# Four graph attention layers on one core: longer row transfers issued at other places, and a rearranged contraction in layer 2

## The chip, the core and the metric

The kernel runs on one core of a Trainium2 chip, in one launch. The metric is the device time in microseconds (us) of that core; the median of three runs stands for a kernel. The core has TensorE (PE, matmuls from SBUF into PSUM), VectorE (DVE), ScalarE (ACT), GpSimd (POOL) and SyncE (SP, which here only issues DMAs). An engine works through its own instructions in order and waits on semaphores for the others. A DMA is issued by an engine's queue and carried by 16 DMA engines shared by all queues. All arithmetic is in fp32.

## The reference, cut to what matters

Four layers, each x = x + layer(relu(layernorm(x))), on 4096 nodes with 256 features and one 4096 x 4096 adjacency matrix (0 or 1, about 0.8% ones). Layer 0 is attention with one head, layer 1 two attentions in a row with four heads, layer 3 one with four heads and a projection. Layer 2 has eight heads of 32 and a bias for each pair of nodes:

```python
h = (x @ W.T).reshape(n, H, D)                      # H = 8, D = 32
logits = leaky_relu(e_l[:, None, :] + e_r[None, :, :], 0.2)
curv_pair = abs(curv_feats[:, None, :] - curv_feats[None, :, :])   # 6 features
logits = logits + gate * einsum('ijf,hf->ijh', curv_pair, Wc)
logits = where((adj > 0)[:, :, None], logits, -1e9)
attn = softmax(logits, axis=1)
out = einsum('ijh,jhd->ihd', attn, h)
```

## The kernel before, in words

**Phases.** For each attention there is a phase `prepare` (L68) and a phase `attend` (L464, layers 0, 1, 3) or `attend_pairwise` (L834, layer 2), with a barrier between phases. `prepare` normalises x, projects it (L262), computes for each node a factor as row i and one as column j, and writes to DRAM the values (`aux`, 128 nodes per block), the row factors (`irow`, and `raw_row` in layer 3) and, in layer 2, `brow` and `krow`.

**attend.** Tiles of IT = 1024 rows i; inside, 32 blocks of 128 j. SyncE loads the adjacency block and the values (L528, L530). ScalarE loads the row factors of a tile, spread over all partitions, with one DMA per head in pieces of 512 bytes (`rows_in`, L536; tiles 0 and 1 at the start, L579, tile it + 2 after a tile's end, L601). VectorE makes the weights (L651), TensorE contracts them with the values (L767, two heads side by side; L778 for one head) and sums them (L745, four abreast, 32 columns of the array each). In layer 3 ScalarE also casts the adjacency (L555) and computes signs (L558) from the raw rows, which VectorE joins (L644). In layer 1 ScalarE and GpSimd also write `less_1`, the adjacency less 1, for layer 2.

**attend_pairwise.** Eight tiles of IT2 = 512 rows i; inside, 32 steps, one for each block of 128 j, in groups of TJ = 4. A step consists of:
- the differences of the curvature features, relu(cj - ci), for two blocks at once (a slot `e` of `diff`, 32 groups g of 16 rows i each). VectorE makes 10 of 16 in a half (L1055), ScalarE 6 (`ON_ACT`, L980). The other rows of `diff` hold the edges (`less_1`, L925), the column factors (`krow`, L928) and ones (L910), which SyncE loads in `slot_in`.
- the bias (L1159): 32 matmuls into PSUM in four chunks of eight, two records each in the trace. PSUM holds two chunks.
- the exponential of a chunk, on ScalarE (L989), into `w[:, k % 2]`, which lies in the space of x.
- the weights (L1074): VectorE takes eight heads of 128 x 512, with differences for a later slot in between.
- the contraction (L1176): eight matmuls of 512 columns, 33 rows of output each (32 values and the sum of the weights), two heads side by side, from a ring of four `aux` tiles (L934).

TensorE's order is bias(n + 1), contract(n). At the end of a tile ScalarE (L1018) and VectorE (L1082) copy the sums out, TensorE turns them (L1190), VectorE divides (L1094 to L1098) and adds them to x rows read back from DRAM (L947, L1105 to L1108), and GpSimd writes these (L961). SyncE waits for that write (L946) before it goes on with the slots of t = 1; ScalarE issues the eight row loads of the next tile ahead of its step k = 1 (L1021). The constants (L897 to L909) are loaded at the start of the block. At its end x is read back in one DMA (L953).

## Time and profile before

| | us |
|---|---|
| three runs | 6561.47, 6562.44, 6567.26 |
| median | 6562.44 |
| profiled execution, its own time | 6559.96 |
| profiled execution, span | 6558.3 |
| TensorE busy | 5777.0 (88%) |
| VectorE busy | 4855.4 (74%) |
| ScalarE busy | 2790.8 (43%) |
| mean granted clock of TensorE | 0.946 of full speed (2.4 GHz) |

The span runs from the first to the last instruction; the time has a few us around it. Matmuls overlap, so a group's time per record is its start-to-start distance, not the duration of one. "Idle before" is the time in which the engine stood still just before the instruction, with what ended it. PEld is the loading of weights, which overlaps the matmuls.

### The profile page before, as it was taken

To read this page: it belongs to the slowest core of one execution; us is meant where nothing else is said; L and a number is where in the kernel's file an instruction comes from. 1 tells how busy PE (TensorE), PEld (TensorE's weight loads), DVE (VectorE), ACT (ScalarE), POOL (GpSimd) and SP (SyncE) were. 2 spreads that over 40 slices of the span, in tenths; PEclk is the share of its full clock that TensorE was granted. 3 is DMA by queue.
4 is the path that set the end of the run, shared out by engine and by line. 5 is a ranking of instruction groups with operands and counts; after the bars stand their busy time and mean duration, and the time that the engine had idled before them with its cause. 6 is when DMAs were issued, how large, how long until landed. Compare 5 with 4: busy or idle time off the path is not lost. (4 is left out here: it accounts for less than half of the span.)

```text
span 6558.3 us, 101524 instructions
## 1 busy us (share of the span) xinstructions
PE 5777.0 (88%) x35603; PEld 3121.2 (48%) x35603; DVE 4855.4 (74%) x7410; ACT 2790.8 (43%) x4335; POOL 25.9 (0%) x50
## 2 busy tenths in 40 slices
PE   5998699995999965999999998999989997589898
PEld 3444122222222234767767676776767675222222
DVE  6766788875888865776767676777767775589897
ACT  2002011112111133555555555555555553478786
POOL 0000000000000000000000000000000000000000
PEclk8999899997999987999999999999999998799999
DMA  4552655544665535333343434334333332433333
GB/s 141 187 180 75 221 199 205 199 179 138 211 216 206 183 109 81 51 60 51 51 59 46 64 47 63 47 54 57 50 61 49 50 49 49 129 123 100 116 101 102
DMA packets 486731, 714.08 MB, mean 109 GB/s; under 512 B 36545, under 2 KB 411169, under 8 KB 478241
## 3 DMA queue, kind: packets, MB, share of 16 engines
q1 hardware_dynamic: 379850, 587.75, 36.8%
q10 hardware_dynamic: 100928, 52.44, 3.1%
q0 software_dynamic: 5760, 71.31, 2.8%
q8 instruction: 123, 2.02, 0.1%
q14 instruction: 70, 0.57, 0.0%
HBM read 609.70 MB, written 101.81 MB: 108 GB/s over the span
## 5 line engine op out<-in xcount | busy, mean ns | idle before, releaser
L1074 DVE SCALAR_TENSOR_TENSOR x<-l_att_rowf,j_part,x 128x512 f32<-128x512 f32 x2048 | 1520.7, 743 | 792.5 <-ACT x L989 792.5
L1159 PE MATMUL ps<-l_att_coef,l_att_diff 121*128 121x128 f32 x16384 | 1930.5, 279 | 176.2 <-DMA l_att_diff<-krow 72.1
L1159 PEld LDWEIGHTS ps<-l_att_coef,l_att_diff 121*128 121x128 f32 x16384 | 1881.4, 195 | 386.9 <-issue 354.6
L989 ACT ACTIVATE x<-ps 128x1024 f32<-128x1024 f32 x1024 | 1048.5, 1024 | 1274.9 <-PE ps L1159 1232.6
L1176 PE MATMUL ps<-x,l_att_aux 128*33 128x512 f32 x4096 | 928.9, 595 | 0.3 <-DVE x L1074 0.3
L1055 DVE TENSOR_SCALAR l_att_diff<-l_att_cj,l_att_ci 96x256 f32 (+1 forms) x2560 | 839.4, 345 | 0.0
L980 ACT ACTIVATE l_att_diff<-l_att_cj,l_att_nci 96x256 f32 (+1 forms) x1536 | 711.5, 496 | 38.8 <-issue 38.8
L651 DVE SCALAR_TENSOR_TENSOR l1a_att_w<-l1a_att_rowf,j_part,l1a_att_adj 128x1024 f32<-128x1024 f32 x512 | 622.0, 1280 | 104.1 <-PE ps L745 52.7
L651 DVE SCALAR_TENSOR_TENSOR l1b_att_w<-l1b_att_rowf,j_part,l1b_att_adj 128x1024 f32<-128x1024 f32 x512 | 622.1, 1280 | 101.6 <-PE ps L745 51.6
L767 PE MATMUL ps<-l_att_w,l_att_aux 128*64 128x512 f32 x2048 | 501.7, 614 | 165.5 <-DVE l_att_w L651 162.7
L651 DVE SCALAR_TENSOR_TENSOR l_att_w<-l_att_rowf,j_part,l_att_edges 128x1024 f32<-128x1024 f32 x512 | 623.7, 1280 | 16.2 <-DVE l_att_edges L644 10.8
L558 ACT ACTIVATE l_att_edges<-l_att_raw,j_part 128x1024 int8<-128x1024 f32 x512 | 547.9, 1151 | 96.6 <-DVE l_att_w L651 96.6
L767 PE MATMUL ps<-l1b_att_w,l1b_att_aux 128*64 128x512 f32 x2048 | 480.1, 610 | 77.6 <-DVE l1b_att_w L651 74.9
L767 PE MATMUL ps<-l1a_att_w,l1a_att_aux 128*64 128x512 f32 x2048 | 480.0, 609 | 72.0 <-DVE l1a_att_w L651 69.3
L778 PE MATMUL ps<-l_att_w,l_att_aux 128*128 128x512 f32 x1024 | 445.1, 595 | 31.3 <-DVE l_att_w L651 28.6
L1176 PEld LDWEIGHTS ps<-x,l_att_aux 128*33 128x33 f32 x4096 | 217.7, 110 | 511.0 <-issue 393.9
L767 PEld LDWEIGHTS ps<-l_att_w,l_att_aux 128*64 128x64 f32 x2048 | 127.8, 138 | 530.7 <-DVE l_att_w L651 368.6
L767 PEld LDWEIGHTS ps<-l1b_att_w,l1b_att_aux 128*64 128x64 f32 x2048 | 137.6, 139 | 407.8 <-issue 223.3
L767 PEld LDWEIGHTS ps<-l1a_att_w,l1a_att_aux 128*64 128x64 f32 x2048 | 137.2, 139 | 401.9 <-issue 223.2
L778 PEld LDWEIGHTS ps<-l_att_w,l_att_aux 128*128 128x128 f32 x1024 | 194.3, 191 | 273.5 <-issue 236.3
L549 ACT ACTIVATE l1b_att_arows<-l1b_att_arows 128x4096 f32<-128x4096 int32 x16 | 57.9, 3616 | 449.6 <-DMA l1b_att_arows<-adj_dram 404.2
L549 ACT ACTIVATE l1a_att_arows<-l1a_att_arows 128x4096 f32<-128x4096 int32 x16 | 57.9, 3616 | 449.1 <-DMA l1a_att_arows<-adj_dram 403.7
(227 smaller groups left out, 3099.3 us busy)
## 6 DMA issues: line engine op xcount, KB each, us to landing
l_att_adj<-adj_t_dram SPq DMA_DIRECT2D x256, 512.0 KB, 3.4
l1a_att_adj<-adj_t_dram SPq DMA_DIRECT2D x128, 512.0 KB, 3.5
l1b_att_adj<-adj_t_dram SPq DMA_DIRECT2D x128, 512.0 KB, 3.6
l_att_diff<-less SPq DMA_DIRECT2D x128, 512.0 KB
l_att_aux<-aux SPq DMA_DIRECT2D x256, 132.0 KB, 5.7
l1a_att_arows<-adj_dram SPq DMA_DIRECT2D x16, 2048.0 KB, 9.4
less<-l1a_att_arows POOLq DMA_DIRECT2D x16, 2048.0 KB, 7.8
l1b_att_arows<-adj_dram SPq DMA_DIRECT2D x16, 2048.0 KB, 9.4
```

Source lines behind the costliest of these rows:

```text
L549: act.add(arows[:].bitcast(F32), arows[:], -1.0).then_inc(s_rc, 1)
L558: act.activation(edges[:, k % 2, h, :], raw[:, it % 2, h, :], ACT.Sign, bias=raw_fj[:, bass.ds(t * UN + k, 1), h]).then_inc(s_sign, 1)
L651: dve.scalar_tensor_tensor(w[:, (k * nh + h) % 8, :], rowf[:, it % 2, h, :], knee[:, bass.ds(t * UN + k, 1), h], edge[:, h, :] if nonzero ...
L767: pe.matmul(ps[64 * e:64 * e + 64, 2 * pair + c, :], a[:, 64 * h:64 * h + 64], w[:, (k * nh + h) % 8, c * BANK:(c + 1) * BANK], start=star ...
L778: ins = pe.matmul(ps[:, 2 * half + c, :], a[:, half * P:(half + 1) * P], w[:, k, c * BANK:(c + 1) * BANK], start=start, stop=False, skip_g ...
L980: ins = act.activation(diff[0:KD, e, g, :], columns, ACT.Relu, bias=nci[:, col:col + 1])
L989: act.activation(w[:, k % 2, :, c * P:(c + 1) * P].rearrange("p h (g i) -> p g h i", i=R), ps[:, 2 * (c % 2):2 * (c % 2) + 2, :].rearrange ...
L1055: ins = dve.tensor_scalar(diff[0:KD, e, g, :], columns, ci[:, col:col + 1], 0.0, ALU.subtract, ALU.max)
L1074: dve.scalar_tensor_tensor(rows, rowf[:, it % 2, h, :], knee[:, bass.ds(t * TJ + k, 1), h], rows, ALU.max, ALU.mult).then_inc(s_w, 1)
L1159: ins = pe.matmul(ps[:, 2 * (c % 2) + g // 4, col:col + P], diff[0:KM, e, c * CG + g, (k % 2) * P:(k % 2 + 1) * P], coef[:, it % 2, c * CG ...
L1176: ins = pe.matmul(ps[64 * e:64 * e + d + 1, OUT + p, :], aux[:, k, (d + 1) * h:(d + 1) * (h + 1)], w[:, k % 2, h, :], start=start, stop=Fa ...
```

## The change

In all layers the row factors lie in DRAM as [head, node], so a tile's rows of all heads come in one DMA with pieces of 4 KB (2 KB in layer 2, one DMA per head). In `attend` the load of tile 1 is issued later. In layer 2 the constants are loaded in `prepare`, the shifts are stored there in their final order, slots are loaded two blocks ahead, the row loads after the first are issued by SyncE, the `aux` ring has two tiles, ten of 16 differences of a half are ScalarE's, heads are contracted four abreast, the sums of heads 0 to 3 come from matmuls with ones, those of heads 4 to 7 from a sum that VectorE keeps over the steps of a tile. x comes back in four pieces.

```diff
# prepare
-        fi = sb("fi", [P, NB, nh])
+        fi = sb("fi", [P, nh, NB])
+            shifts = sb("shifts", [P, nh, NB])
+                pair["constants_in"](sp)
-                brow = pair["brow"].rearrange("b h n -> (b h) n")
-                    sp.dma_start(brow[k * P:(k + 1) * P, :], boundt[:, k, :]).then_inc(s_out, 16)
+                for h in range(nh):
+                    sp.dma_start(pair["shifts"].rearrange("t (b g h n) -> (t b) h g n", b=IT2 // P, h=nh, n=R)[:, h],
+                                 boundt[h * NB % P:h * NB % P + NB, h * NB // P, :].rearrange("b (g n) -> b g n", n=R)
+                                 ).then_inc(s_out, 16)
...
# attend
             def rows_in(it):
-                for h in range(nh):
-                    act.dma_start(rowf[:, it % 2, h, :].rearrange("p (b n) -> p b n", n=P),
-                                  layer["irow"][it * IB:(it + 1) * IB, h, :].partition_broadcast(P)
+                act.dma_start(rowf[:, it % 2], layer["irow"][:, it * IT:(it + 1) * IT].partition_broadcast(P)
+                              ).then_inc(s_rowf[it % 2], 16)
+                if nonzero:
+                    act.dma_start(raw[:, it % 2], layer["raw_row"][:, it * IT:(it + 1) * IT].partition_broadcast(P)
                                   ).then_inc(s_rowf[it % 2], 16)
             rows_in(0)
-            rows_in(1)
+            if not nonzero:
+                act.wait_ge(s_w, RING * nh)
+                rows_in(1)
...
                         for k in range(UN):
                             signs(0, 0, k)
+                        rows_in(1)
...
# attend_pairwise, SyncE
+            def ahead(it, t, k):
+                target = after(*after(it, t, k))
+                if target[0] < NIT2:
+                    slot_in(*target)
+            slot_in(0, 0, 0)
             shift_in(0)
+            slot_in(0, 0, 1)
             shift_in(1)
             for it in range(NIT2):
+                for t in range(3):
+                    for k in range(TJ):
+                        ahead(it, t, k)
+                        aux_in(it, t, k)
+                        if t == 1 and it + 1 < NIT2:
+                            if it > 0:
+                                sp.wait_ge(s_w, it * NB * nh)
+                            rows_in(it + 1, range(2 * k, 2 * k + 2))
+                    if t == 1 and 0 < it < NIT2 - 1:
+                        shift_in(it + 1)
+                    if t == 2:
+                        sp.wait_ge(s_xd, it + 1)
+                        sp.dma_start(xr[:], x_rows[:, it * IB2:(it + 1) * IB2, :]).then_inc(s_xi, 16)
...
+            sp.wait_ge(s_pv, NIT2 * NB + AR - 1)
+            sp.wait_ge(s_ws, NIT2 * NB + 1)
+            for q in range(4):
+                if q == 2:
+                    sp.wait_ge(s_xo, 16 * NIT2)
+                sp.dma_start(x[:, q * NB // 4:(q + 1) * NB // 4, :], x_rows[:, q * NB // 4:(q + 1) * NB // 4, :]
+                             ).then_inc(pair["x_back"][q], 16)
...
# ScalarE
                 if c == 0:
-                    act.wait_ge(s_pv, n + TJ - 1)
+                    act.wait_ge(s_pv, n + AR - 1)
+                    act.wait_ge(s_ws, n + 1)
-            rows_in(0)
-            rows_in(1)
             for half in range(2):
                 differences(0, 0, 0, half, mine)
+            rows_in(0)
...
-                            if it + 1 < NIT2:
-                                act.wait_ge(s_w, it * NB * nh)
-                                rows_in(it + 1)
                         step(it, t, k)
+                        if it == 0 and k == 1:
+                            act.wait_ge(s_c2, 1)
+                            act.copy(coef[0:KD, 1, :, :], coef[0:KD, 0, :, :]).then_inc(s_c3, 1)
...
# VectorE, step
-                for h in range(nh):
+                for h in order:                       
                     rows = w[:, k % 2, h, :]
                     dve.scalar_tensor_tensor(rows, rowf[:, it % 2, h, :], knee[:, bass.ds(t * TJ + k, 1), h], rows,
                                              ALU.max, ALU.mult).then_inc(s_w, 1)
-                    for r in todo[h:h + 1] if h < nh - 1 else todo[h:]:
-                        difference(*target, half, r)
+                dve.wait_ge(s_w, n * nh + 4)
+                last_four = w[:, k % 2, 4:nh, :]
...
+                    dve.wait_ge(s_ws, n + 2)
+                    dve.tensor_tensor(wsum[:], wsum[:], last_four, ALU.add).then_inc(s_ws, 1)
+                for r in todo:
+                    difference(*target, half, r)
...
# TensorE, contract
+                for q, half in enumerate((1, 0)):
...
+                    for e in range(4):
+                        h = 4 * half + e
+                        pe.wait_ge(s_w, n * nh + 4 * q + e + 1)
+                        pe.matmul(ps[32 * e:32 * e + 32, OUT + half, :], aux[:, k % AR, (d + 1) * h:(d + 1) * h + d],
+                                  w[:, k % 2, h, :], start=start, stop=False, skip_group_check=True)
...
+                for e in range(4):
+                    ins = pe.matmul(ps[32 * e:32 * e + 32, OUT + 2, :], one_cols[:], w[:, k % 2, e, :],
+                                    start=start, stop=False, skip_group_check=True)
                 ins.then_inc(s_pv, 1)
...
# TensorE, end of a tile
+                pe.wait_ge(s_ws, (it + 1) * NB + 2)
+                if it > 0:
+                    pe.wait_ge(s_evd, it * 2)
+                for e in range(4):
+                    ins = pe.matmul(ps[32 * e:32 * e + 32, OUT + 3, :], one_cols[:], wsum[:, e, :],
+                                    start=True, stop=False, skip_group_check=True)
+                ins.then_inc(s_summed, 1)
...
```

The constants of AR and ON_ACT are 2 and 10. Layer 3's `prepare` waits for each quarter of x (`x_back`) before the statistics that read it.

## Rows read from the trace of the kernel before

**Rows 1.** The page's costliest groups; source row (ns min/median/max, first and last start).
```profile
L1159 PE MATMUL ps<-l_att_coef,l_att_diff 121*128 121x128 f32 x16384 | 1930.5, 279 | 176.2 <-DMA l_att_diff<-krow 72.1
...
L1074 DVE SCALAR_TENSOR_TENSOR x<-l_att_rowf,j_part,x 128x512 f32<-128x512 f32 x2048 | 1520.7, 743 | 792.5 <-ACT x L989 792.5
...
L1176 PE MATMUL ps<-x,l_att_aux x4096: 592/592/618, 2558.2 to 5491.3; 128*33 128x512 f32 x196
```

**Rows 2.** Timeline of layer 2: start us, us, engine, line [idle before <-releaser].
```profile
4101.05 1.02 ACT L989 ACTIVATE x<-ps 128x1024 f32<-128x1024 f32 x1 [0.37 <-PE ps L1159]
...
4101.97 0.50 ACT L980 ACTIVATE l_att_diff<-l_att_cj,l_att_nci 96x256 f32 x1
...
4102.73 3.63 PE L1176 MATMUL ps<-x,l_att_aux 128*33 128x512 f32 x16
...
4103.75 1.29 ACT L980 ACTIVATE l_att_diff<-l_att_cj,l_att_nci 96x256 f32 x3
...
4106.28 7.41 PE L1159 MATMUL ps<-l_att_coef,l_att_diff 121*128 121x128 f32 x64
...
4113.63 3.63 PE L1176 MATMUL ps<-x,l_att_aux 128*33 128x512 f32 x16
...
4114.92 0.75 DVE L1074 SCALAR_TENSOR_TENSOR x<-l_att_rowf,j_part,x 128x512 f32<-128x512 f32 x1 [2.89 <-ACT x L989]
```

**Rows 3.** Timeline of layer 1, four abreast, then two abreast.
```profile
715.07 1.92 PE L745 MATMUL ps<-l1a_att_w,l1a_att_aux 128*32 128x512 f32 x16
...
716.92 3.65 PE L767 MATMUL ps<-l1a_att_w,l1a_att_aux 128*64 128x512 f32 x16
```

**Rows 4.** VectorE: a group by shape, and two rows of the timeline.
```profile
L416 DVE TENSOR_TENSOR l1a_hs<-l1a_hs,j_part 128x2048 f32<-128x2048 f32 x4 | 8.9, 2284 | 0.0
...
2505.91 7.96 DVE L1055 TENSOR_SCALAR l_att_diff<-l_att_cj,l_att_ci 96x256 f32<-96x256 f32 x30
...
5485.39 5.39 DVE L1074 SCALAR_TENSOR_TENSOR x<-l_att_rowf,j_part,x 128x512 f32<-128x512 f32 x8 [5.51 <-ACT x L989]
```

**Rows 5.** Timeline of the start of layer 2's attention.
```profile
2498.92 0.42 ACT L1006 ACTIVATE l_att_nci<-l_att_ci 96x256 f32<-96x256 f32 x1 [44.10 <-DMA l_att_coef<-same_i_dram]
...
2499.37 38.74 ACTq L972 DMA_DIRECT2D l_att_rowf<-irow  x16
...
2541.02 17.21 PE L1159 MATMUL ps<-l_att_coef,l_att_diff 121*128 121x128 f32 x128 [64.28 <-ACT l_att_diff L980]
```

**Rows 6.** Change of row tile: source row of the copy, timeline.
```profile
L1018 ACT COPY l_att_ot<-ps x14: 586/588/592, 2899.8 to 5134.6; 128x512 f32<-128x512 f32 x14
...
2908.56 1.02 ACT L989 ACTIVATE x<-ps 128x1024 f32<-128x1024 f32 x1 [7.65 <-issue]
...
2909.64 6.52 PE L1159 MATMUL ps<-l_att_coef,l_att_diff 121*128 121x128 f32 x32 [5.82 <-ACT x L989]
...
2919.65 1.97 PE L1190 MATMUL ps<-ident,l_att_ot 128*128 128x128 f32 x16
```

**Rows 7.** Layer 2 to 3: DMA issue (KB, us to landing), timeline.
```profile
x<-x_rows SPq DMA_DIRECT2D x1, 4096.0 KB, 14.2
...
5520.88 3.90 DVE L307 BATCH_NORM_STATS2 l_st<-x  x8 [19.43 <-PEq L1232]
```

**Rows 8.** Layer 3: waits (us, times, longest), VectorE's timeline.
```profile
ACT l_att_adj L555 <- issue: 89.5, 3, 56.9
...
5902.30 1.23 DVE L644 TENSOR_TENSOR l_att_edges<-l_att_edges,l_att_adj 128x2048 int16<-128x2048 int16 x1 [23.47 <-ACT l_att_edges L558]
...
6330.87 1.23 DVE L644 TENSOR_TENSOR l_att_edges<-l_att_edges,l_att_adj 128x2048 int16<-128x2048 int16 x1 [6.18 <-ACT l_att_edges L558]
```

**Rows 9.** Layer 1's wait, layer 3's stretch (last: DMA share, GB/s).
```profile
DVE l1a_att_w L651 <- DMA l1a_att_rowf<-irowl1a: 31.1, 1, 31.1
...
5660.00:5670.00 10.00, 0.00 (x0) 0.00 (x0) 0.00 (x0) 0.00 (x0) 0.00 (x0) 0.50 0.92 240
```

**Rows 10.** Source row of the value tiles' loads.
```profile
DMA to landing us min/median/max: 1.9/5.7/19.1
```

More of the change, by code:

```diff
@@ L286, in _ @@
                 pe.wait_ge(s_rt, 1)
-                for r in range(2):
+                for r, rows_of in enumerate((shifts[:].rearrange("p h b -> p (h b)"), bound[:, 1, :])):
                     for k in range(FK):
                         pe.transpose(ps[:, 5, (r * FK + k) * P:(r * FK + k + 1) * P],
-                                     bound[:, r, k * P:(k + 1) * P], ident[:]).then_inc(s_ft, 1)
+                                     rows_of[:, k * P:(k + 1) * P], ident[:]).then_inc(s_ft, 1)
             if layer["mean"]:
@@ new lines, in _ @@
+                with sp.Fori(3, NT - 1) as t:
+                    for k in range(TJ):
+                        ahead(it, t, k)
+                        aux_in(it, t, k)
+                for k in range(TJ):
+                    ahead(it, NT - 1, k)
+                    aux_in(it, NT - 1, k)
+            sp.wait_ge(s_pv, NIT2 * NB + AR - 1)
[5 more added lines that the diff above has]
+                             ).then_inc(pair["x_back"][q], 16)
@@ L979, in differences @@
                     columns, col = difference_columns(it, t, e, g)
-                    ins = act.activation(diff[0:KD, e, g, :], columns, ACT.Relu, bias=nci[:, col:col + 1])
+                    ins = act.activation(diff[0:KD, e, g, :], columns, ACT.Relu, bias=ci[:, col:col + 1])
                     if r == HALF - 1:
@@ L1069, in step @@
                 todo = list(mine) if more else []
-                dve.wait_ge(s_in[k], (it * NT + t) * 16 + 16)
+                dve.wait_ge(s_in[k % AR], number(it, t, k) // AR * 16 + 16 if isinstance(t, int) else (it * (NB // AR) + t * (TJ // AR) + k // AR) * 16 + 16)
                 dve.wait_ge(s_x, n * NCH + NCH + 2)
-                for h in range(nh):
+                for h in order:
                     rows = w[:, k % 2, h, :]
@@ L1188, in turn_outs @@
                     for b in (2 * r, 2 * r + 1):
-                        for p in range(4):
-                            ins = pe.transpose(ps[:, b, p * P:(p + 1) * P], ot[:, p, b * P:(b + 1) * P], ident[:])
+                        for p in range(2):
+                            pe.transpose(ps[:, b, p * P:(p + 1) * P], ot[:, p, b * P:(b + 1) * P], ident[:])
+                        for p in range(2):
+                            ins = pe.matmul(ps[:, b, F + 4 * p:F + 4 * p + 4], ot[:, 2 + p, b * P:(b + 1) * P],
+                                            ident[:, 0:P:32], start=True, stop=True)
                     ins.then_inc(s_ot, 1)
@@ L1240, in build @@
         s_x = [ctx.enter_context(nc.semaphore(f"x_in{k}")) for k in range(4)]
+        s_x2 = [ctx.enter_context(nc.semaphore(f"x_back{k}")) for k in range(4)]
         s_i, s_c = ctx.enter_context(nc.semaphore("ident_in")), ctx.enter_context(nc.semaphore("constants"))
@@ L1279, in build, with own, constants_in @@
-            phase(prepare, "p2", l2)
-            phase(attend_pairwise, "l2", l2)
+            with ExitStack() as scope:
+                def own(what, shape):
+                    return scope.enter_context(nc.sbuf_tensor(f"pair_{what}", shape, F32))
+                cj, ci, gwr, gate = own("cj", [KD, N]), own("ci", [KD, GN]), own("gwr", [KD, NH2]), own("gate", [KD, 1])
+                coef = own("coef", [KM, 2, G2, P])
+                s_k = scope.enter_context(nc.semaphore("pair_constants_in"))
+                def constants_in(sp):
+                    for f in range(NF):
+                        part = slice(f * R, (f + 1) * R)
+                        sp.dma_start(cj[part, :], a["curv_t"][f, :].partition_broadcast(R)).then_inc(s_k, 16)
+                        sp.dma_start(gwr[part, :], a["wc_t"][f, :].partition_broadcast(R)).then_inc(s_k, 16)
+                    sp.dma_start(ci[:], a["curv_g"]).then_inc(s_k, 16)
+                    sp.dma_start(gate[:], a["gate"].partition_broadcast(KD)).then_inc(s_k, 16)
+                    sp.dma_start(coef[0:KD, 0, 0, :], a["same_i"][0:KD, :]).then_inc(s_k, 16)
+                    for q in range(2):
+                        sp.dma_start(coef[KD:KM - 1, q, :, :], a["same_i"][KD:KM - 1, :].unsqueeze(1)
+                                     .broadcast_to([R + NH2, G2, P])).then_inc(s_k, 16)
+                l2 = dict(name="l2", nh=8, d=32, src=x, norm=True, w=a["w2"], jvec=a["ar2"], ivec=a["al2"],
+                          aux=dram("aux2", [NB, P, F + 8]), irow=dram("irow2", [8, N]), elu=False, mean=True,
+                          pair={"curv": a["curv"], "wc": a["wc"], "gate": a["gate"], "constants_in": constants_in,
+                                "one_row": a["one_row"], "krow": dram("krow2", [NB, 8, P]), "x_rows": dram("x_rows", [N, F]),
+                                "less_1": less_1, "shifts": dram("shifts2", [NIT2, IT2 * NH2]), "x_back": s_x2,
+                                "tiles": (cj, ci, gwr, gate, coef), "loaded": (s_k, 16 * (2 * NF + 5))})
+                phase(prepare, "p2", l2)
+                phase(attend_pairwise, "l2", l2)
```

180 lines of the change are left out of this document (75 added, 105 removed).

## The prediction

> **What bounds the kernel now.** I read the costliest groups first, then the timeline of a quiet stretch of layer 2, then the places where TensorE stood still. In the groups [rows 1] the reader is to see that layer 2's attention costs most: 16384 records of the bias matmul, before which TensorE waited 176 us in all, and 4096 of the contraction, while VectorE's weight instruction waited 792.5 us for ScalarE's exponentials. The timeline of one step (one block of 128 j for 512 rows i) says why [rows 2]: contraction begins at 4102.73, bias at 4106.28, the next contraction at 4113.63. So a step is 3.55 + 7.34 = 10.89 us with nothing between, and TensorE is the bound. There are 8 x 32 = 256 steps, 256 x 10.89 = 2788 us. The first bias matmul is at 2541.0 [rows 5] and the last contraction starts at 5491.3 and takes 0.6 [rows 1], which is 2951 us: 163 us lie at the changes of row tile and in the slow beginning. What precedes 2541 and what happens in layers 0, 1 and 3 comes on top.
>
> **Part 1, the steady step of layer 2.** TensorE before: 8 matmuls of 512 columns, two heads side by side, 16 records in 3.55 us, 0.222 us each. After: 8 value matmuls and 4 of ones (heads 0 to 3), all four abreast, so 24 records. What four abreast cost is shown by layer 1's sums [rows 3]: 16 records from 715.07 to 716.92, 0.1157 us each. 24 x 0.1157 = 2.78 us, so the step becomes 7.34 + 2.78 = 10.12 us, 0.77 less; 256 x 0.77 = **197 us**. Bounds: exactly half of today's record, 24 x 0.111 = 2.66 us (228 us gained), or the whole-group figure 1.92 / 16 = 0.120, 2.88 us (171 us gained).
>
> Does another engine take over? VectorE: eight weight instructions back to back take 5.39 us, 0.66 apart; the new sum of 128x2048 is like the product in the preparation, 2.28 us; differences stand 7.96 / 30 = 0.265 apart, and six remain of ten [rows 4]. 5.31 + 2.25 + 1.59 = 9.15 us, under 10.12, so TensorE stays the bound but VectorE's slack falls from 2.9 us [rows 2] to about 0.9. ScalarE: an exponential occupies 0.92 us, a difference (1.29 - 0.50) / 2 = 0.40 [rows 2]; 4 x 0.92 + 10 x 0.40 = 7.7 us per step, and per chunk of bias 0.92 + 0.80 = 1.72 us against 7.34 / 4 = 1.84. It just fits, and a slip would first eat VectorE's slack. Latencies: weights begin 1.3 us after the bias ends (4113.63 to 4114.92) and take 5.3, so they end 6.6 us after it, the contraction wants them 2.78 + 7.34 = 10.1 us after it; the new wait of the exponential for the sum of two steps earlier is met long before. These edits cost nothing while 3.5 us of cover last.
>
> The ring of value tiles shrinks from four to two. A tile is now asked for when contraction n - 2 ends and VectorE wants it 7.34 + 1.3 = 8.6 us later; the landing takes 5.7 us in the middle [rows 10]. Hidden, with 3 us to spare.
>
> **Part 2, the changes of row tile.** The copy at a tile's end comes seven times, from 2899.8 to 5134.6 [rows 6]: 372.5 us per tile, less 32 x 10.89 gives 24.0 us per change. Of that, 72.1 / 7 = 10.3 us is the wait for the edge slot [rows 1]: SyncE queues it behind the wait for the old x rows to be written. It now asks for slots two blocks ahead and takes the x rows only at t = 2, by which time they are long written. Another 5 to 6 us is ScalarE issuing eight row loads ahead of an exponential (idle 7.65 us, released by issue) [rows 6]; these go to SyncE at t = 1. On SyncE they stand before later slots and value tiles, 0.4 us of issue each, two per step, behind no unmet wait. About 3 us is the half clock that follows: 32 records take 6.52 us where 3.7 is usual [rows 6]. What stays is the turning of the outputs, 1.97 us [rows 6], about 1.5 us of its waits, and new: four matmuls over the sums, 16 / 2 x 0.1157 = 0.9 us, a drain of 0.3 us. VectorE has some 8.5 us of extra work per change (copies, reciprocals, adds) and only 0.9 us of slack per step; walking the order, its weights of block 2 end about 1 us after TensorE wants them, the 3.5 us of cover taking the rest. Sum about 7 us. 24 - 7 = 17, times 7 = **119 us**; bounds: 60 (VectorE's 8.5 us all on the path) and 150 (only the turning left).
>
> **Part 3, the start of layer 2.** ScalarE and VectorE wait until 2498.9 for constants that SyncE loads in the attention block, then ScalarE issues 16 row loads for 38.7 us before its first differences, and the first bias matmul starts at 2541.0 after 64.3 us idle [rows 5]. Now the constants come in the preparation, under 55 us of other work, and ScalarE computes differences first. The block begins at about 2478.3 (2541.0 - 64.3 is the last preparation matmul, 2476.7). Next late: the first edge slot and the ones row, asked for at once, about 10 us by the 10.3 us above; VectorE's coefficients and half of its differences, about 8 us. First bias at about 2490, **50 us** gained. The row loads then run beside the first bias; they take about 11 us (2 MB) and the first weights want them 10 us later, a loss of 0 to 5 us. The eight scattered stores of the shifts move into the preparation's end, at worst 8 us later than now; I take 4 us. ScalarE's copy of the coefficients in step 1 costs about 2 us once. Net **44 us**, bounds 28 and 52.
>
> **Part 4, from layer 2 to 3.** The reload of x, 4 MB in one piece, lands 14.2 us after its issue, and the statistics start at 5520.9, after 19.4 us of idle VectorE [rows 7]. Half of x is now asked for before the last stores, the statistics wait per quarter, and no one waits at the block's end: start near 5508. The loads of the weights queue behind the second half, 2 us back. **11 us**, bounds 5 and 14.
>
> **Part 5, row loads in layers 0, 1 and 3.** In layer 3 ScalarE's cast waits three times for issue, 89.5 us in all, 56.9 the longest [rows 8]: 16 loads of 512 KB at the start, 8 at each of two changes. At the changes VectorE waits 23.5 us for the edges, at the third change, which has no row loads, 6.2 us [rows 8]: 17 us, the other (with (89.5 - 56.9) / 2 = 16.3 per issue stretch) like it, less 1 us for the two loads left: **31 us**. At the start 4 MB instead of 8 stand ahead of the first cast, next to 2.6 MB of edges and values: 6.6 MB at the 295 GB/s of the x reload (4.19 MB in 14.2 us) [rows 7] take 22 us, plus 1 for the issue, against 39 us now: **16 us**. At the only-rows rate of 240 GB/s [rows 9] it would be 28 us and 11 gained; near 350, 20 gained. In layer 1 VectorE waits 31.1 us for the rows [rows 9], once in each half; with the second set held back until four blocks are done, 2 of 4 MB drop out, but the 4.5 MB of edges, values and rows of the adjacency stay beside them. I take 9 us each, **18 us**, bounds 6 and 24. Layer 0 has one head, 1 us.
> The Trainium skill, DMA: Bandwidth & Descriptors, section Specifications, puts line rate at transfers of 512 B and more. By it the pieces of 512 B are already as good as those of 4 KB, and only the order and the number of bytes ahead would gain; the rows above (240 GB/s with 512 B pieces, 295 with 1 KB) speak against it in part. By that rule part 5 would be some 8 us smaller.
>
> **Sum.** 197 + 119 + 44 + 11 + 31 + 16 + 18 + 1 = 437 us. The profiled execution took 6559.96 us (span 6558.3), so 6123 us; the median of the three runs is 2.5 us above it, so **6125 us**.
>
> **Rivals.** A: as above, 6125, with 6060 to 6185 by the bounds of all parts (chance 0.65).
> B: VectorE's backlog at a tile change is not covered, since 8.5 us must be worked off at 0.9 us per step, and TensorE stalls for all of it: 7 x 8.5 = 60 us more, 6185. For: the slack is thin. Against: 3.5 us of cover (0.14).
> C: VectorE becomes the bound. If the sum over 2048 elements meets traffic or costs 3.6 us like a reduction of that size, a step is 10.5 us: 0.38 x 256 = 97 us more, 6222 (0.10).
> D, on the other side, slower: the two value buffers. A step can't be shorter than (landing + weights 5.3 + contraction 2.8) / 2. At 5.7 us of landing that is 6.9 us and hidden; it decides from (2 x 10.12 - 8.1) = 12.1 us on, and the kernel is slower than before from a step of 10.12 + 437 / 256 = 11.8 us, a landing of 15.6 us. At 19.1 us, the longest seen, the step is 13.6 and the kernel 7020 us. For: row loads and slots share the queue. Against: the middle value is 5.7 and 19.1 belongs to the crowded start (0.03).
> E: the change doesn't do what it says: four abreast are no faster than two with this operand layout. 24 x 0.222 = 5.33 us, step 12.67, 6125 + 653 = 6778. Against: layer 1's rows (0.02).
> F: better than A, since slower clock stretches vanish and starts overlap more: near 6040 (0.06).
>
> **Chances and range.** About 0.2% is what a measurement of this kernel can tell from no change. Faster needs A, B, C or F, 0.95, less a little for several small failures at once: 0.94; same 0.02; slower 0.04. The range leaves out F's far end and D, E: 6050 to 6235.
>
> **What would show it.** In the new profile: contractions of 24 records in 2.8 us and a step of 10.1 us; VectorE idle under 1.5 us per step, before the weights, released by ScalarE's exponential; no wait for the edge slot at tile changes and 355 us or less from one tile's copy to the next (32 x 10.12 + 7 = 331 expected); first bias within 15 us of the block's start; casts of layer 3 without issue waits over 2 us. Wrong if VectorE shows no idle time and TensorE waits for weights in every step, or if weights wait for value tiles.

## The result, and the profile of the changed kernel

The changed kernel takes **6119.5 us** (median of four runs, 6114.5 to 6121.4), the kernel before beside it 6562.4 (four runs, 6561.5 to 6567.3): a ratio of 0.9322, with a 95% interval of 0.9306 to 0.9339. The forecast was 6125, with 6050 to 6235. The profiled execution took 6121.4 us, its span 6119.8, 438.5 less than the span before.

The page first: the busy lines, and of the costliest groups those that answer to [rows 1].

```profile
PE 5555.2 (91%) x37779; PEld 3060.3 (50%) x37779; DVE 5141.5 (84%) x6665; ACT 3155.4 (52%) x5360; POOL 25.9 (0%) x50
...
L1188 PE MATMUL ps<-pair_coef,l_att_diff 121*128 121x128 f32 x16384 | 1903.7, 277 | 35.6 <-DMA l_att_diff<-krow 27.0
L1086 DVE SCALAR_TENSOR_TENSOR x<-l_att_rowf,j_part,x 128x512 f32<-128x512 f32 x2048 | 1379.6, 746 | 215.9 <-ACT x L1002 213.1
```

TensorE stood still before the bias for 35.6 us instead of 176.2, and 27.0 of them are one wait at layer 2's start. VectorE's wait for the exponentials has shrunk from 792.5 to 213.1 us: it has got the sum over four heads (L1096) and given up differences.

A quiet stretch of layer 2, answering to [rows 2] (timeline: start us, us, engine, line, [idle before <-releaser]):

```profile
3700.12 1.92 PE L1202 MATMUL ps<-x,l_att_aux 128*32 128x512 f32 x16
3701.86 1.04 PE L1207 MATMUL ps<-x,one_cols 128*32 128x512 f32 x8
3702.84 7.41 PE L1188 MATMUL ps<-pair_coef,l_att_diff 121*128 121x128 f32 x64
...
3706.74 2.28 DVE L1096 TENSOR_TENSOR l_att_wsum<-l_att_wsum,x 128x2048 f32<-128x2048 f32 x1
...
3710.18 1.92 PE L1202 MATMUL ps<-x,l_att_aux 128*32 128x512 f32 x16
...
3711.49 5.39 DVE L1086 SCALAR_TENSOR_TENSOR x<-l_att_rowf,j_part,x 128x512 f32<-128x512 f32 x8 [0.90 <-ACT x L1002]
```

A step is 3710.18 - 3700.12 = 10.06 us (10.055 over two steps): 2.72 of contraction and sums, 7.34 of bias, nothing between. VectorE has 0.90 us of idle time left in it.

A change of row tile, TensorE alone:

```profile
2818.91 1.04 PE L1248 MATMUL ps<-l_att_wsum,one_cols 128*32 128x512 f32 x8
2820.24 7.38 PE L1188 MATMUL ps<-pair_coef,l_att_diff 121*128 121x128 f32 x64 [0.29 <-issue]
2827.55 1.92 PE L1202 MATMUL ps<-x,l_att_aux 128*32 128x512 f32 x16
...
2833.45 2.02 PE L1188 MATMUL ps<-pair_coef,l_att_diff 121*128 121x128 f32 x16 [0.55 <-DVE l_att_att L1121]
2835.82 5.60 PE L1188 MATMUL ps<-pair_coef,l_att_diff 121*128 121x128 f32 x48 [0.35 <-DVE l_att_att L1121]
...
2851.40 2.95 PE L1202 MATMUL ps<-x,l_att_aux 128*32 128x512 f32 x15
```

No wait for an edge slot and no half clock (64 records of bias in 7.4 us): what is left is the matmul over the sums, the turning (2830.26 to 2833), three short waits and one contraction stretched by late weights. The source row of the copy at a tile's end, against [rows 6], gives the tile:

```profile
L1030 ACT COPY l_att_ot<-ps x14: 586/590/594, 2820.1 to 4789.3; 128x512 f32<-128x512 f32 x14
```

(4789.3 - 2820.1) / 6 = 328.2 us per tile, less 32 x 10.055 = 321.8: **6.4 us** per change. The kernel before had 372.5 us per tile. Its step, from one contraction's start to the next [rows 2], is 4113.63 - 4102.73 = 10.90 us (the prediction's 10.89 is 0.01 short), so a change cost 372.5 - 348.8 = 23.7 us, 17.3 more than now.

That holds for six changes. At the seventh the kernel before has no next tile, so ScalarE issues no row loads there. Its trace:

```profile
5130.36 3.63 PE L1176 MATMUL ps<-x,l_att_aux 128*33 128x512 f32 x16
5134.30 7.38 PE L1159 MATMUL ps<-l_att_coef,l_att_diff 121*128 121x128 f32 x64 [0.31 <-PE ps L1176]
5141.61 3.63 PE L1176 MATMUL ps<-x,l_att_aux 128*33 128x512 f32 x16
```

The two contractions are 11.25 us apart, where the same two are 18.7 to 20.0 us apart at the first six changes (with the pause and the half clock of [rows 6]). So the seventh cost 7.8 us less, and 9.5 are gained there.

The start of layer 2, against [rows 5]; the block begins at 2461.2:

```profile
2464.67 6.48 SPq L916 DMA_DIRECT2D l_att_diff<-krow  x1
...
2471.19 9.09 SPq L922 DMA_DIRECT2D l_att_aux<-aux  x1
...
2486.62 13.59 PE L1188 MATMUL ps<-pair_coef,l_att_diff 121*128 121x128 f32 x98 [26.95 <-DMA l_att_diff<-krow]
```

and in the windows view of that stretch (from:to, us, busy times, clock, DMA share, GB/s):

```profile
2461.00:2471.00 10.00, 0.00 (x0) 0.00 (x0) 9.46 (x21) 8.51 (x21) 0.00 (x0) 0.50 0.94 99
2471.00:2481.00 10.00, 0.00 (x0) 0.00 (x0) 0.06 (x1) 0.00 (x0) 0.00 (x0) 0.50 1.09 124
```

All 16 DMA engines are busy, and move only 99 to 124 GB/s. TensorE waits for the first slot, asked for from 2461.5 on, until 2486.6.

Where the 438.5 us came from, each as a difference of like rows of the two traces:

| part | foretold | measured |
|---|---|---|
| 1, steady step, 256 x (10.90 - 10.055) | 197 | 216 |
| 2, tile changes, 6 x 17.3 + 9.5 | 119 | 113 |
| 3, start of layer 2 | 44 | 36 |
| 4, layer 2 to 3 | 11 | 8.5 |
| 5, inside layer 3 | 31 | 31 |
| 5, start of layer 3 | 16 | 17 |
| 5, layer 1, both halves | 18 | 17 |
| rest | 1 | 0 |

Part 3: TensorE's idle time fell from 64.3 to 26.95 us, 37.3 gained. From the first bias to the end of the last contraction there are 2625.1 us (2486.6 to 5111.7) instead of 2950.9: 325.8 less, where parts 1 and 2 make 329. Of the missing 3 us, 1 is lost right behind the start, where the second contraction begins 11.18 us after the first (2503.50 to 2514.68) instead of 10.055, so 36 stay for part 3. The other 2 to 3 are lost at the last contraction, which waits for VectorE's weights; they are in the rest, with 1 us won in layer 0.

### The profile page after: what moved, and what is told of

Same layout as the page of the kernel before. It is cut to its first block and busy times, and to the rows that moved or that the text cites. A ratio compares the mean times of both kernels' runs of the same rounds, so it can differ in the third digit from the quotient of the medians.

```text
span 6119.8 us, 106870 instructions
## 1 busy us (share of the span) xinstructions
PE 5555.2 (91%) x37779; PEld 3060.3 (50%) x37779; DVE 5141.5 (84%) x6665; ACT 3155.4 (52%) x5360; POOL 25.9 (0%) x50
## 3 DMA queue, kind: packets, MB, share of 16 engines
q8 instruction: 131, 2.15, 0.2%
## 5 line engine op out<-in xcount | busy, mean ns | idle before, releaser
L1188 PEld LDWEIGHTS ps<-pair_coef,l_att_diff 121*128 121x128 f32 x16384 | 1854.4, 192 | 245.2 <-issue 244.1
L1188 PE MATMUL ps<-pair_coef,l_att_diff 121*128 121x128 f32 x16384 | 1903.7, 277 | 35.6 <-DMA l_att_diff<-krow 27.0
L1086 DVE SCALAR_TENSOR_TENSOR x<-l_att_rowf,j_part,x 128x512 f32<-128x512 f32 x2048 | 1379.6, 746 | 215.9 <-ACT x L1002 213.1
L1002 ACT ACTIVATE x<-ps 128x1024 f32<-128x1024 f32 x1024 | 1045.3, 1021 | 608.7 <-PE ps L1188 608.7
L992 ACT ACTIVATE l_att_diff<-pair_cj,pair_ci 96x256 f32 (+1 forms) x2560 | 1120.9, 497 | 0.0
L1096 DVE TENSOR_TENSOR l_att_wsum<-l_att_wsum,x 128x2048 f32<-128x2048 f32 x248 | 566.6, 2285 | 0.0
L1202 PE MATMUL ps<-x,l_att_aux 128*32 128x512 f32 x4096 | 503.8, 598 | 0.0
L1067 DVE TENSOR_SCALAR l_att_diff<-pair_cj,pair_ci 96x256 f32 (+1 forms) x1536 | 424.2, 344 | 0.0
```

Source lines behind the costliest of these rows:

```text
L992: ins = act.activation(diff[0:KD, e, g, :], columns, ACT.Relu, bias=ci[:, col:col + 1])
L1002: act.activation(w[:, k % 2, :, c * P:(c + 1) * P].rearrange("p h (g i) -> p g h i", i=R), ps[:, 2 * (c % 2):2 * (c % 2) + 2, :].rearrange ...
L1067: ins = dve.tensor_scalar(diff[0:KD, e, g, :], columns, ci[:, col:col + 1], 0.0, ALU.add, ALU.max)
L1086: dve.scalar_tensor_tensor(rows, rowf[:, it % 2, h, :], knee[:, bass.ds(t * TJ + k, 1), h], rows, ALU.max, ALU.mult).then_inc(s_w, 1)
L1096: dve.tensor_tensor(wsum[:], wsum[:], last_four, ALU.add).then_inc(s_ws, 1)
L1188: ins = pe.matmul(ps[:, 2 * (c % 2) + g // 4, col:col + P], diff[0:KM, e, c * CG + g, (k % 2) * P:(k % 2 + 1) * P], coef[:, it % 2, c * CG ...
```

## The experiments

All are edits of the changed kernel but one. Each was run once, the last one four times. The kernel before, run beside them, took 6558.7, 6554.3, 6558.6 and 6564.1 us.

**Is TensorE the bound of a step?** TensorE sums heads 4 to 7 as well, VectorE's sum goes.

```diff
                     ins = pe.matmul(ps[32 * e:32 * e + 32, OUT + 2, :], one_cols[:], w[:, k % 2, e, :], ...
+                for e in range(4):
+                    ins = pe.matmul(ps[32 * e:32 * e + 32, OUT + 3, :], one_cols[:], w[:, k % 2, 4 + e, :], ...
# VectorE
-                    dve.tensor_tensor(wsum[:], wsum[:], last_four, ALU.add).then_inc(s_ws, 1)
```

> The sums of heads 4 to 7 go back to TensorE (four more ones matmuls per block, four side by side), VectorE's sum over 2048 elements goes. Theory (TensorE is the bound of a step): 8 more records of 0.1133 us, step 10.055 + 0.91 = 10.96 us, 233 us more over 256 steps, VectorE idle some 4 us per step. Rival (VectorE with 9.15 us of work plus its waits for the exponentials sets the step): losing 2.29 us of VectorE's work would pay for the matmuls, step 10.1 us or less and the time within 20 us.

Measured: 6315.7 us, 196 more. The contractions start at 3701.72 and 3712.63, a step of 10.91 us; VectorE's wait for exponentials grew to 954.3 us, 3.7 per step. The rival falls: 2.3 us less work for VectorE pays for nothing. The expected 233 were 37 too many. Eight records cost 0.86 us instead of 0.91 (13 us in all). A tile change costs 4.3 us instead of 6.4 (15 us in all), since the matmul over the sums at its end is gone, and no weights are late behind it. Of the other 9 us, 4.5 lie ahead of the first bias of layer 2 (2482.15 instead of 2486.62), which this edit doesn't touch.

**Do neighbours matter in "four abreast"?** Only the order of the eight value matmuls changes.

```diff
-                for q, half in enumerate((1, 0)):
-                    for e in range(4):
+                for e in range(4):
+                    for q, half in enumerate((1, 0)):
```

> Only the order of the eight value matmuls changes: heads 4, 0, 5, 1, 6, 2, 7, 3, so that each pair of neighbours writes the same quarter of the output partitions. Theory (four run together only if neighbours go to four different quarters): a matmul alone takes 8 x 0.1133 = 0.907 us, and of the row of eight 4 | 0,5 | 1,6 | 2,7 | 3 run one after another: 5 x 0.907 = 4.5 instead of 1.8 us, step 12.8 us, some 690 us more. Rival (the engine finds what can run together, whatever the order): no change, step 10.06.

Measured: 6122.5 us, and a contraction like the other, 16 records from 3707.36 to 3709.10:

```profile
3707.36 1.95 PE L1202 MATMUL ps<-x,l_att_aux 128*32 128x512 f32 x16
3709.10 1.06 PE L1207 MATMUL ps<-x,one_cols 128*32 128x512 f32 x8
```

My theory of the order falls: eight matmuls, two for each quarter of the output partitions, take 1.74 us in either order.

**How much slack has VectorE?** ScalarE's share of a half's 16 differences goes from 10 to 6, and to 12.

```diff
-    ON_ACT = 10
+    ON_ACT = 6
```

> Six instead of ten differences of a block on ScalarE, ten instead of six on VectorE. VectorE then has 9.15 + 4 x 0.265 = 10.2 us per step, ScalarE 6.1. Theory (VectorE's slack is only some 0.9 us per step and it works through its queue without stops): VectorE becomes the bound, step 10.3 to 10.6 us, 60 to 140 us more, and the tile changes grow since no slack is left to work off the copies. Rival (VectorE's 0.9 us idle is a fixed wait for the exponential that would shrink away): step stays 10.06 to 10.2, under 40 us more.

> Twelve differences of a block on ScalarE, four on VectorE: VectorE 8.6, ScalarE 8.5 us per step. Theory (TensorE is the bound; VectorE's slack of 0.9 us is enough in the steady step): step stays 10.055, VectorE idle 1.4 us, tile changes at most 1 us shorter, total within 10 us. Rival (VectorE's backlog costs at each tile change): the 6.4 us of a change falls by 1 to 3 us, 7 to 20 us gained. Against both: ScalarE at 1.72 + 0.40 us per bias chunk on 1.84 falls behind inside the chunks and holds back bias, step 10.2 or more.

Measured with 6: 6156.3 us, 37 more. VectorE's timeline has no gap left, and its work is the step:

```profile
3706.58 5.40 DVE L1086 SCALAR_TENSOR_TENSOR x<-l_att_rowf,j_part,x 128x512 f32<-128x512 f32 x8
3711.88 2.30 DVE L1096 TENSOR_TENSOR l_att_wsum<-l_att_wsum,x 128x2048 f32<-128x2048 f32 x1
3714.08 2.73 DVE L1067 TENSOR_SCALAR l_att_diff<-pair_cj,pair_ci 96x256 f32 x10
3716.71 5.40 DVE L1086 SCALAR_TENSOR_TENSOR x<-l_att_rowf,j_part,x 128x512 f32<-128x512 f32 x8
```

5.30 + 2.20 + 2.63 = 10.13 us, so VectorE is the bound by 0.08 us. ScalarE's copies at the tiles' ends run from 2813.5 to 4819.0, 334.25 us per tile, less 32 x 10.13: 10.1 us per change, 3.7 more than with slack. Each expectation was half right. The step and the time are those of the rival (10.06 to 10.2, under 40 us more): the waits for the exponentials vanished. But VectorE did become the bound and the changes did grow, as the theory said; its 10.3 us and more had counted those waits as fixed. So the 0.9 us are real slack. With 12: 6113.6 us, a step of 10.05, 327.7 us per tile, 5.9 per change, as the theory said. VectorE's idle time at L1086 rose from 215.9 to 343.3 us and bought 0.5 us per change. The time is 6 us shorter, which a single run can't tell from none: the changed kernel's own four runs are 7 us apart.

**SyncE's order at the tile change.** First both of its changes undone, then one, then the row loads back on ScalarE.

```diff
 # slots_late
-            slot_in(0, 0, 0)
...
-                target = after(*after(it, t, k))
-                if target[0] < NIT2:
-                    slot_in(*target)
+                slot_in(it, t, k)
...
 # slots_late and x_rows_early
-                    if t == 2:
+                    if t == 0:
                         sp.wait_ge(s_xd, it + 1)
```

> The order of SyncE's queue is put back at two points: a slot of edges is asked for in its own block instead of two blocks ahead, and the wait for the old x rows stands at t = 0 again. The row loads stay on SyncE, in long pieces. Theory (the 10.3 us wait for the edge slot at a tile change was SyncE's order, and goes by that): it comes back, a tile takes 328.2 + 10 = 338 us, TensorE waits for the first edge row at all seven changes, some 70 us more in all. Rival (the wait went because long pieces leave the DMA engines free): at most 2 us per change, under 15 us in all.

> Only the wait for the old x rows goes back from t = 2 to t = 0 of a tile; slots are still asked for two blocks ahead. Theory (what stood behind that wait was the slot; two blocks ahead are 20 us, the stores of the old tile take less): nothing, a tile stays 328.2 us within 1, so the slots' lead is the part that counts. Rival (the wait at t = 0 is long enough to hold even slots two blocks ahead): 3 to 10 us per change, 20 to 70 us in all, TensorE waiting for an edge row in the first blocks of a tile.

Measured: x_rows_early 6118.4 us, a tile of 328.2 us (2817.9 to 4787.2), nothing lost, as its theory said. slots_late took **7059.1 us**, slower than the kernel before, which neither theory had. The page and the timeline of a steady stretch:

```profile
L1184 PE MATMUL ps<-pair_coef,l_att_diff 121*128 121x128 f32 x16384 | 2169.5, 300 | 713.1 <-DMA l_att_diff<-krow 648.1 <-DVE l_att_diff L1063 46.8 <-issue 18.1
```

```profile
3701.88 1.04 PE L1203 MATMUL ps<-x,one_cols 128*32 128x512 f32 x8
...
3703.11 0.36 SPq L922 DMA_DIRECT2D l_att_aux<-aux  x1
3703.67 0.28 SPq L916 DMA_DIRECT2D l_att_diff<-krow  x1
...
3707.81 9.62 PE L1184 MATMUL ps<-pair_coef,l_att_diff 121*128 121x128 f32 x64 [4.89 <-DMA l_att_diff<-krow]
```

TensorE waits for the edge slot 115 times, not seven. With two value tiles, SyncE holds each tile's load until the contraction two blocks back has ended (3703.11, behind the contraction that ends at 3702.9), and the slot stands behind it in the queue (3703.67), when TensorE wants it at once. The waits are 648.1 of the 940 us lost against the changed kernel. Most of the rest is the slow clock behind them: the 64 records above take 9.62 us instead of 7.41, with a granted clock of 0.50 from 3707.8 to 3712, and all bias records 2169.5 us instead of 1903.7. The kernel before asked for its slots as late, but with a ring of four tiles, and waited at the seven changes only. So the early slots are no matter of the tile change alone: with the smaller ring about every second block would wait without them.

The wait behind the x rows has to be tested where it was, in the kernel before, with its ring of four:

```diff
# the kernel before
+                for t in (1, 2):
+                    for k in range(TJ):
+                        slot_in(it, t, k)
+                        aux_in(it, t, k)
                 sp.wait_ge(s_xd, it + 1)
                 sp.dma_start(xr[:], x_rows[:, it * IB2:(it + 1) * IB2, :]).then_inc(s_xi, 16)
-                with sp.Fori(1, NT) as t:
+                with sp.Fori(3, NT) as t:
```

> The kernel before with one edit: SyncE's wait for the old x rows, and the load behind it, stand after the third group of four blocks of a tile instead of after the first. Theory (the wait for the edge slot, 10.3 us per change, is the slot queued behind that wait): TensorE's wait for the edge row of 72.1 us at seven changes falls under 10, but ScalarE's eight row loads stay; they lay partly beside that wait, so a tile takes 372.5 - 7 to 10 us = 363 to 366, and the time 50 to 72 us less than before. Rival (the slot came late for another reason, the row loads ahead of it in the DMA engines): under 15 us less.

Measured: 6474.0 us, 84.6 less than the kernel before beside it.

```profile
L1163 PE MATMUL ps<-l_att_coef,l_att_diff 121*128 121x128 f32 x16384 | 1914.9, 278 | 104.7 <-ACT l_att_diff L984 64.8 <-ACT x L993 31.2 <-DVE l_att_att L1102 6.4
```

The 72.1 us of waiting for the edge row [rows 1] are gone. The copies run from 2900.0 to 5059.7, 359.95 us per tile, 12.5 less: the 10.3 us of the wait and some 2 of the slow clock behind it. That is more than the theory's 7 to 10 us per tile and 50 to 72 in all. It had taken ScalarE's row loads to lie partly beside the wait, but they don't: TensorE's wait for ScalarE's exponentials is 31.2 us (L993) here, and 31.2 (L989) in the kernel before as well. The two costs of a change stand one behind the other.

```diff
# SyncE issues only the rows of tile 1; ScalarE, after its copies at k = 1:
+                            if it + 1 < NIT2:
+                                act.wait_ge(s_w, it * NB * nh)
+                                rows_in(it + 1)
```

> The eight row loads of the next tile go back from SyncE to ScalarE, in one row at k = 1 of a tile's first block group, after its two copies; long pieces stay. Six changes have them (the first such set is still loaded by SyncE). Theory (5 to 6 us of a change were ScalarE's issue ahead of an exponential): a tile takes 328.2 + 5 = 333 us, some 30 us more in all. Rival (the old cost was the 512 B pieces, each of which makes an issue long, and eight issues of long pieces take under 1 us on ScalarE): a tile grows by less than 1.5 us.

Measured: 6155.7 us, 36 more; 334.7 us per tile (2814.0 to 4822.0), 6.5 more, and the bias waits 25.6 us for ScalarE's exponential (L1002), against 0.9 in the changed kernel. Long pieces don't make an issue ahead of an exponential cheap; the place does.

**The start of layer 2.**

```diff
                 differences(0, 0, 0, half, mine)
+            act.wait_ge(s_b, 17)
             rows_in(0)
```

> At the start of layer 2 ScalarE issues its first row loads (2 MB) only after the first chunk of bias, instead of right behind its first differences. TensorE's first bias waits 27.0 us for the first edge slot. Theory A (the row loads crowd the slot out of the DMA engines): the slot lands 8 to 12 us earlier, the first weights follow 5 to 10 us earlier, total 5 to 10 us less. Theory B (the slot's own loads to few partitions are slow, whatever runs beside them): first bias at the same distance from the block's start within 2 us, and the first weights 0 to 8 us later because the rows come later.

Measured: 6118.9 us, the same. The first bias comes 21.6 us after the last matmul of the preparation instead of 26.95, so the rows do crowd the slot, by 5 us. But the first weights start 40.6 us after that matmul (2495.17 - 2454.6) instead of 37.7 (2497.33 - 2459.7). Both differences are clear of chance: in the eight other runs with this start the two distances are 25.8 to 28.8 and 37.3 to 39.0 us. What is moved out of the slot's way comes back as the rows' own wait. Both theories were half right.

**Order or pieces in layers 1 and 3?**

```diff
             rows_in(0)
-            if not nonzero:
-                act.wait_ge(s_w, RING * nh)
-                rows_in(1)
+            rows_in(1)
```

> The long pieces stay, the order of the row loads in layers 0, 1 and 3 goes back: the second set of rows is asked for right behind the first. Theory (the order gains at each start, as in the terms of 9 us for layer 1 and 16 for layer 3): first weights of layer 1a some 8 to 11 us later after the block's start (its wait for the rows 28 to 31 instead of 20.0 us), of 1b likewise, first cast of layer 3 some 10 to 16 us later, 30 to 38 us more in all; the waits for value tiles later in layer 1 (25.4 and 42.8 us) fall by some 5 us each, since no row load stands among them. Rival (the long pieces give the gain, the order nothing): starts within 2 us of the changed kernel's, total within 10 us. The two changes inside layer 3 stay without issue waits by both.

Measured: 6117.8 us, the same. VectorE waits 19.85 us for layer 1a's rows, where the changed kernel's row is

```profile
694.67 6.07 DVE L654 SCALAR_TENSOR_TENSOR l1a_att_w<-l1a_att_rowf,j_part,l1a_att_adj 128x1024 f32<-128x1024 f32 x5 [19.97 <-DMA l1a_att_rowf<-irowl1a]
```

and ScalarE's first cast in layer 3 waits 39.3 us instead of 39.8. The rival holds: the gain at the starts, from waits of 31.1 us [rows 9], is that of the long pieces, and the order gave none. (Long pieces also mean one DMA for a tile's rows instead of one per head; no run separates the two.) The value tiles are late for 18.4 and 37.5 us in layer 1, instead of 25.4 and 42.8. But in the ten other runs that keep the new order these waits are 17.8 to 25.2 and 35.6 to 43.1 us, so they say nothing of the order. These runs, like this one, also end the preparation of layer 2 at 2452.2 to 2454.9, where the changed kernel's profiled execution is at 2459.7: the 17 us of layer 1 in the table are uncertain by some 5.

**A version beyond the change.** GpSimd is idle in layer 2. It adds up heads 4 to 7, VectorE 0 to 3, and TensorE's sums go from 28 of 32 blocks of a tile.

```diff
# GpSimd, in each block of t >= 1
+                pool.wait_ge(s_w, n * nh + 4)
+                    pool.tensor_tensor(ot[:], ot[:], four, ALU.add).then_inc(s_wp, 1)
# VectorE
-                last_four = w[:, k % 2, 4:nh, :]
+                last_four = w[:, k % 2, 0:4, :]
```

> A version beyond the changed kernel: GpSimd, idle in layer 2, adds up the weights of heads 4 to 7 (128x2048 per block, into the buffer that turned outputs use at a tile's end), VectorE those of heads 0 to 3; the four ones matmuls per block stay only in the first four blocks of a tile. Twelve differences on ScalarE, four on VectorE. Theory (TensorE is the bound and nothing else near): a step is 7.34 + 1.81 = 9.15 us, 0.9 less in 28 of 32 steps of a tile, 4 more matmuls at its end: about 195 us less than the changed kernel, 5920. Rival (VectorE and GpSimd slow each other down, or GpSimd takes over 8 us for a sum): VectorE's weight instruction over 0.70 us or waits of the exponential for GpSimd's sum, step above 10.06 and the time above 6120.

Measured: 6741.2 us, worse than both. Steady steps begin 12.91 us apart:

```profile
3903.11 5.37 DVE L1120 SCALAR_TENSOR_TENSOR x<-l_att_rowf,j_part,x 128x512 f32<-128x512 f32 x8
3905.99 6.91 POOL L992 TENSOR_TENSOR l_att_ot<-l_att_ot,x 128x2048 f32<-128x2048 f32 x1 [6.01 <-DVE x L1120]
...
3908.61 6.44 DVE L1130 TENSOR_TENSOR l_att_wsum<-l_att_wsum,x 128x2048 f32<-128x2048 f32 x1
```

GpSimd's addition ends at 3912.90, VectorE's 2.15 us later, about its usual length of 2.29. So GpSimd was given two heads only, to be done before VectorE's additions, and VectorE six:

```diff
-                pool.wait_ge(s_w, n * nh + 4)
+                pool.wait_ge(s_w, n * nh + 2)
-                    pool.tensor_tensor(ot[:], ot[:], four, ALU.add).then_inc(s_wp, 1)
+                    pool.tensor_tensor(ot[:, 0:2], ot[:, 0:2], two, ALU.add).then_inc(s_wp, 1)
# VectorE
+                        dve.tensor_tensor(ot[:, 2:4], ot[:, 2:4], two, ALU.add)
```

> From the fourth-last idea on: GpSimd adds up only heads 4 and 5 (128x1024), begun as soon as their two weights exist and over before VectorE's own additions; VectorE adds heads 6 and 7 (128x1024, new) and 0 to 3 (128x2048); TensorE sums per block only in the first four blocks of a tile. Twelve differences on ScalarE. Theory (the long additions of the run with 128x2048 on each were the two engines excluding each other while both read two tensors: VectorE's 2.29 became 6.4 us, ending 2.2 us after GpSimd's): with GpSimd's addition inside VectorE's weight instructions, 3.5 us or less long, VectorE's additions take 2.29 and 1.2 us again, VectorE is the bound with 5.31 + 2.2 + 1.1 + 1.06 = 9.7 us per step, a tile takes some 8 us less net, the time about 6060, 50 us less than the changed kernel. Rival (GpSimd also slows VectorE's weights or runs long, some 7 us whatever the size): VectorE's additions lengthen again, a step of over 10.06 us, no gain or a loss against the changed kernel.

Measured: 6520.3 us (four runs, 6517.3 to 6522.9), 0.9934 of the kernel before (0.9918 to 0.9951), 401 us worse than the changed kernel.

```profile
3900.27 5.37 DVE L1120 SCALAR_TENSOR_TENSOR x<-l_att_rowf,j_part,x 128x512 f32<-128x512 f32 x8
...
3901.83 6.05 POOL L992 TENSOR_TENSOR l_att_ot<-l_att_ot,x 128x1024 f32<-128x1024 f32 x1 [5.82 <-DVE x L1120]
...
3905.77 3.19 DVE L1131 TENSOR_TENSOR l_att_ot<-l_att_ot,x 128x1024 f32<-128x1024 f32 x1
3908.89 2.28 DVE L1138 TENSOR_TENSOR l_att_wsum<-l_att_wsum,x 128x2048 f32<-128x2048 f32 x1
```

GpSimd began 1.6 us into VectorE's eight weight instructions, yet ended at 3907.88, 2.24 us after them; with 2048 elements it was 3912.90 - 3908.48 = 4.42, twice that. It seems to have got nothing done beside them, while they kept their length (0.741 us mean). VectorE's addition then ended 1.08 us after GpSimd's, and the exponentials that reuse the buffer waited 538.9 us in all for VectorE's last addition (L1138), the bias 273.7 for the exponentials. The idea "inside the weight instructions" fails, it seems, because these shut GpSimd out as well. No version beat the changed kernel by more than a single run can tell.

## Why the prediction was right, point by point

The mechanisms of the two large parts were right. That the sum came within 2 us is partly luck: part 1 gave 19 us more than foretold, and parts 2, 3 and 4 gave 6, 8 and 2.5 less.

**Part 1** was right in mechanism and a little small. The term "24 x 0.1157 = 2.78" measured 2.72 (16 records of the values 1.74, eight of ones 0.98), inside its bounds of 2.66 and 2.88; the step before was 10.90 instead of 10.89. That TensorE is the bound is shown by the step of 10.91 us with eight more records. VectorE's 9.15 us per step is confirmed twice: 0.90 us of idle time at 10.055, and 10.13 us with four more differences.

**Part 2** was right for six changes: 17.3 us instead of 17. "Times 7" was one too many, because the last change had no row loads to lose; it gave 9.5. The largest piece, the slot queued behind the wait for the x rows, is shown by the edit to the kernel before. ScalarE's issue ("another 5 to 6 us") and the half clock behind it ("about 3 us") are together the 7.8 us by which the seventh change was cheaper, and rows_on_act lost 6.5 by bringing them back. Rival B, VectorE's backlog of 8.5 us on the path, is priced by the run with six: without any slack a change costs 3.7 us more, not 8.5. Rival C, VectorE as the bound, would need more than 10.055 us of work per step; the sum took 2.28 us, not 3.6, and VectorE has 9.15.

**Part 3** is the part with a wrong step in it. The step "the first edge slot and the ones row, asked for at once, about 10 us by the 10.3 us above" took a wait in the middle of a tile for the price of a load at a start. There the ones row, two edge loads of 512 KB, three loads of column factors, two shifts and eight row loads are asked for within 8 us (2461.2 to 2469.2), and the first bias came 25.4 us after the block's beginning instead of about 12, missing the "within 15 us" too: 37 us gained instead of 50. What saved the bounds of 28 and 52 is that the losses put behind it, 4 us for the shifts and 2 for the coefficients, came to 1. That moving the row loads only shifts the wait is shown; why the slot still takes 21.6 us without them is open, since its own loads to few partitions were not tried alone.

**Part 4** measured 8.5 for 11: x's statistics start 18.5 us after the last contraction (5111.7 to 5130.2) instead of 29.0 (5491.9 to 5520.9), and layer 3's weights cost the 2 us foretold.

**Part 5** has the right sum by a wrong reason. The terms of 16 and 18 us rested on fewer bytes ahead ("with the second set held back, 2 of 4 MB drop out"). The run with the old order shows that what is asked for behind does not delay what stands in front, and that the long pieces, with the fewer DMAs that they allow, give the whole gain. The rule of the Trainium skill that is cited there would have had only the order and the bytes ahead gain; the measurement decides against it for these broadcast row loads. The 31 us inside layer 3 are the issue of eight loads against two, as worked out.

**Rival D** was given 0.03, on a landing time. The landing never came near (4.8 us in the middle, against 5.7). But slots_late shows another road from two value buffers to a slower kernel: not how long a load takes, but when the queue gets to it. The early slots and the small ring are one change; I had costed them as two.

## What to carry to other kernels

When a ring of buffers shrinks, follow its wait through the queue that issues the load, and ask what stands behind it there; a load that must not wait is put in front. Here two blocks, as many as the ring had lost, were enough. Count a cost at each place where it is paid: of seven changes only six had the row loads. A start is priced from a start: loads asked for together share the engines, and taking one away is paid where its own reader waits. Before work is moved to an idle engine, try one instruction of it beside the neighbour it would run with.

## What the runs showed of the hardware

**VectorE and GpSimd exclude each other** when both read two tensors from SBUF. An addition of 128x2048 took VectorE 2.29 us alone and 6.44 beside GpSimd's, one of 128x1024 3.19, and each ended its usual length after GpSimd's. The Trainium skill, SBUF — State Buffer, section Who interferes with whom, says that a VectorE instruction with two SBUF inputs contends with a GpSimd instruction that reads SBUF, that the port pair they share is an exclusive lock, and that the order of issue decides who blocks. The additions agree. The row of eight weight instructions shows one thing more: GpSimd's addition, begun in the middle of them, ended only 2.24 us after the last with 1024 elements and 4.42 with 2048, and they were not slowed (0.741 and 0.743 us each).

**Four matmuls abreast** don't need neighbours in different quarters: 1.74 us for 16 records with either order. How far apart they may stand was not tried.

**Full DMA engines need not move much:** a share of 1.09 at 124 GB/s at layer 2's start, against 1.02 at 396 GB/s at layer 1a's (688 to 693 us of the changed kernel). The share tells that a load queues, not that bandwidth is used.
